# A two-layer perceiver block on one core: PE branch order, indexer, fill and score-ring order, and router weights by one tanh

## What was changed

Five things, cut to the core. The two bodies of the branch change places. In sublayer 2 the products `iw` and `V` move to bank 4 and ahead of the index products, key chunk 7 moves behind them on each engine, and 28 fillers become 10. In the fill the filler stands at later tiles. In the loop the tile of every fourth step is scored one step earlier, ahead of `sum_rows`, so that the product with the maxima takes its ring slot one tile later from the third unit on. Both routers take the two greatest logits first and get the weights 0.5 + 0.5 tanh(gap / 2) and 0.5 - 0.5 tanh(gap / 2); the GELU tables are loaded ahead of the layer norm's copy.

```diff
     for m in range(TILES):
-        if m >= S_FILL - 2 and (m - S_FILL + 2) % 8 == 0:
+        if m in (S_FILL - 2, S_FILL + 6):
             order.append(("max", (m - S_FILL + 2) // 8))
+        elif m > S_FILL + 7 and (m - S_FILL - 7) % 8 == 0:
+            order.append(("max", (m - S_FILL + 1) // 8))
         order.append(("tile", m))
...
# ScalarE
-            key_hi(7)
             for r in range(2):
                 act.wait_ge(sem("hs_ps"), r + 1)
...
                                bias=w("wC", bias)).then_inc(sem("qk_b"), 1)
+            key_hi(7)
...
+            act.preload_act_table(ACT.Gelu_apprx_tanh)
             ln_turned(2, bank(4)[:, 0:256])
...
-            router_exp(0)
-            act.preload_act_table(ACT.Gelu_apprx_tanh)
+            def router_tanh(i):
+                act.wait_ge(sem("rt_gap"), i + 1)
+                act.activation(rt[:, i, 2:4], rt[:, i, 0:2], ACT.Tanh, scale=0.5).then_inc(sem("rt_tanh"), 1)
+
+            router_tanh(0)
...
+            act.preload_act_table(ACT.Gelu)
             ln_turned(5, bank(4)[:, 0:256])
-            router_exp(1)
-            act.preload_act_table(ACT.Gelu)
+            router_tanh(1)
...
# VectorE
             rotate(qr, bank(0), w("wC", "bq"), w("wC", "bqs"), t1, t2, w("cst", "cos"), w("cst", "sin"), "rotated")
-            key_rest(7)
             v.wait_ge(sem("iw_ps"), 1)
...
                                                idx[(i - 1) % 2][:, b, :], ALU.mult, ALU.add).then_inc(sem("idx"), 1)
+
+            key_rest(7)
...
+            def router_top(i, logits):
+
+                top = rt[:, i, 16:32].rearrange("p (b n) -> p b n", b=B)
                 for b in range(B):
+                    v.max(top[:, b, :], logits[:, b, :]).then_inc(sem("rt_top"), 1)
+                v.wait_ge(sem("rt_top"), 2 * i + 2)
+                v.tensor_tensor(rt[:, i, 0:2], top[:, :, 0], top[:, :, 1], ALU.subtract).then_inc(sem("rt_gap"), 1)
                 return top
+            def router_second(i):
+                v.wait_ge(sem("rt_tanh"), i + 1)
+                link(v.tensor_scalar(rt[:, i, 6:8], rt[:, i, 2:4], -0.5, 0.5, ALU.mult, ALU.add))
...
# TensorE
             query_key(0)
+            for b in range(B):
+                q = slice(128 * b, 128 * b + 128)
+                mm(bank(4)[:, 256 + IH * b:256 + IH * b + IH], hT[1][:, q], w("wC", "iw"))
+                ins = mm(bank(4)[:, q], hT[1][:, q], w("wC", "v"))
+            ins.then_inc(sem("iw_ps"), 1)
             pe.wait_ge(sem("index_T"), 3)
...
+            query_key(1)
             keys(7)
-            pe.wait_ge(sem("k_res"), 8)
-            for b in range(B):
...
-            ins.then_inc(sem("iw_ps"), 1)
-            query_key(1)
             pe.wait_ge(sem("rotated"), 1)
...
-            awake(28, to=2, cols=256)
+            awake(10, to=2, cols=256)
...
-            for b in range(B):
-                ins = mm(bank(7)[:, 8 * b:8 * b + 8], hT[2][:, 128 * b:128 * b + 128], w("wD", "r"))
-            ins.then_inc(sem("router_ps"), 1)
             for c in range(FC):
                 mm(hidden2(c), w("wD", "w1")[:, 128 * c:128 * c + 128],
                    hT[2][:, :]).then_inc(sem("hidden_ps"), 1)
+                if c == 1:
+                    for b in range(B):
+                        ins = mm(bank(7)[:, 8 * b:8 * b + 8], hT[2][:, 128 * b:128 * b + 128], w("wD", "r"))
+                    ins.then_inc(sem("router_ps"), 1)
...
                     if 1 <= m < G:
                         stack_queries(m)
+                    elif m >= G:
                         awake(1, to=6)
...
-                    if m < TILES:
+                    if m < TILES and (n < 4 or n % 4 != 3):
                         score(m)
...
                     if at >= 4 and at % 4 == 0:
+                        if m + 2 < TILES:
+                            score(m + 2)
                         sum_rows(at // 4 - 1)
...
-            with pe.If(any_masked != 0):
+            with pe.If(any_masked == 0):
+                wide_attention(False)
+            with pe.Else():
                 wide_attention(True)
-            with pe.Else():
-                wide_attention(False)
```

More of the change, by code:

```diff
@@ L517, in _ @@
             act.activation(aT, bank(1)[:, 0:256], ACT.Copy).then_inc(sem("turned"), 1)
+            act.preload_act_table(ACT.Gelu_apprx_tanh)
             ln_turned(2, bank(4)[:, 0:256])
-            def router_exp(i):
-                act.wait_ge(sem("rt_max"), i + 1)
-                for b in range(B):
-                    act.activation(rt[:, i, 8 * b:8 * b + 8], rt[:, i, 16 + 8 * b:24 + 8 * b], ACT.Exp,
-                                   bias=rt[:, i, 32 + b:33 + b],
-                                   accum_out=rt[:, i, 34 + b:35 + b]).then_inc(sem("rt_exp"), 1)
-            router_exp(0)
-            act.preload_act_table(ACT.Gelu_apprx_tanh)
+            def router_tanh(i):
+                act.wait_ge(sem("rt_gap"), i + 1)
+                act.activation(rt[:, i, 2:4], rt[:, i, 0:2], ACT.Tanh, scale=0.5).then_inc(sem("rt_tanh"), 1)
+            router_tanh(0)
             for c in range(FC):
@@ L652, in with_bias @@
                                 ALU.add).then_inc(sem("xb"), 1)
+            link(v.memset(rt[:, 1, 48:64], GONE))
             v.wait_ge(sem("ld_x"), 16)
@@ L776, in _ @@
             rotate(qr, bank(0), w("wC", "bq"), w("wC", "bqs"), t1, t2, w("cst", "cos"), w("cst", "sin"), "rotated")
-            key_rest(7)
             v.wait_ge(sem("iw_ps"), 1)
-            v.tensor_tensor(iw[:, :, :], bank(7)[:, 256:256 + B * IH].rearrange("p (b h) -> p b h", b=B),
+            v.tensor_tensor(iw[:, :, :], bank(4)[:, 256:256 + B * IH].rearrange("p (b h) -> p b h", b=B),
                             row("b_iw").unsqueeze(1).to_broadcast([128, B, IH]), ALU.add).then_inc(sem("iw"), 1)
-            v.tensor_tensor(V, bank(7)[:, 0:256].rearrange("p (b d) -> p b d", b=B),
+            v.tensor_tensor(V, bank(4)[:, 0:256].rearrange("p (b d) -> p b d", b=B),
                             row("a0_bv").unsqueeze(1).to_broadcast([128, B, D]), ALU.add).then_inc(sem("V"), 1)
@@ L837, in _ @@
             v.tensor_scalar(flag[:, :], flagf[:, :], 0.0, None, ALU.is_lt).then_inc(sem("flag"), 1)
[L839 to L846, removed]
@@ L848, in router_top @@
-            def router_top(i):
-                v.wait_ge(sem("rt_exp"), 2 * i + 2)
-                link(v.reciprocal(rt[:, i, 68:70], rt[:, i, 34:36]))
-                for b in range(B):
-                    ins = v.tensor_scalar(rt[:, i, 36 + 8 * b:44 + 8 * b], rt[:, i, 8 * b:8 * b + 8],
-                                          rt[:, i, 68 + b:69 + b], None, ALU.mult)
-                    ins.then_inc(sem("rt_p"), 1)
-                for b in range(B):
[L856 to L861, removed]
-                return top
+            def router_top(i, logits):
+                top = rt[:, i, 16:32].rearrange("p (b n) -> p b n", b=B)
+                for b in range(B):
+                    v.max(top[:, b, :], logits[:, b, :]).then_inc(sem("rt_top"), 1)
+                v.wait_ge(sem("rt_top"), 2 * i + 2)
+                v.tensor_tensor(rt[:, i, 0:2], top[:, :, 0], top[:, :, 1], ALU.subtract).then_inc(sem("rt_gap"), 1)
+                return top
@@ L870, in _ @@
-            link(v.tensor_reduce(rt[:, 0, 78:80], rt[:, 0, 74:78].rearrange("p (b n) -> p b n", b=B), AX.X, ALU.add))
+            router_top(0, bank(7)[:, 0:16].rearrange("p (b n) -> p b n", b=B))
+            router_second(0)
+            link(v.tensor_scalar(rt[:, 0, 4:6], rt[:, 0, 2:4], 0.5, 0.5, ALU.mult, ALU.add))
+            link(v.tensor_tensor(rt[:, 0, 8:10], rt[:, 0, 4:6], rt[:, 0, 6:8], ALU.add))
             for b in range(B):
-                v.scalar_tensor_tensor(XB[2][:, b, :], row("f0_b2"), rt[:, 0, 78 + b:79 + b], X[2][:, b, :],
+                v.scalar_tensor_tensor(XB[2][:, b, :], row("f0_b2"), rt[:, 0, 8 + b:9 + b], X[2][:, b, :],
@@ L876, in _ @@
             for b in range(B):
-                v.scalar_tensor_tensor(X[3][:, b, :], part2(b), rt[:, 0, 78 + b:79 + b],
+                v.scalar_tensor_tensor(X[3][:, b, :], part2(b), rt[:, 0, 8 + b:9 + b],
                                        XB[2][:, b, :], ALU.mult, ALU.add).then_inc(sem("x_ready"), 1)
@@ L1009, in _ @@
             v.wait_ge(sem("router_ps"), 2)
-            router(1, bank(7)[:, 256:272].rearrange("p (b n) -> p b n", b=B))
-            top = router_top(1)
-            link(v.memset(top[:, :, 2:8], -1.0))
+            logits = rt[:, 1, 32:48].rearrange("p (b n) -> p b n", b=B)
+            link(v.tensor_tensor(logits, bank(7)[:, 256:272].rearrange("p (b n) -> p b n", b=B),
+                                 row("f1_rb").unsqueeze(1).to_broadcast([128, B, NE]), ALU.add))
+            top = router_top(1, logits)
+            pair = rt[:, 1, 48:64].rearrange("p (b n) -> p b n", b=B)
+            link(v.tensor_copy(pair[:, :, 0:2], top[:, :, 0:2]))
```

(29 more changed lines are left out.)

## The computation

```python
def router_weights(logits):            # 8 experts, the two greatest
    p = softmax(logits); tp, ti = top_k(p, 2)
    return tp / tp.sum(), ti

x += bidaf_attention(ln(x), ctx)                    # 1: max, softmax and products with ctx
h = ln(x)                                           # 2: sparse self attention
index = sum_h relu(iq_h @ ik.T) * iw_h              #    4 index heads
keep = top_k(index, 32)                             #    32 keys a query
x += softmax(rope(q) @ rope(k).T / sqrt(D), keep) @ v @ w_o.T
h = ln(x)                                           # 3: feed-forward
x += (gelu_tanh(h @ w1 + b1) @ w2 + b2) * sum(router_weights(h @ router_w))
x += cross_attention(ln(x), ctx, mask)              # 4: 16 heads of 8, 2048 keys, masked where mask == 0
x += rope_attention(ln(x))                          # 5: 16 heads of 8, 128 keys
h = ln(x)                                           # 6: mixture of 8 experts, 64 wide each
x += sum_e w_e * (gelu(h @ W1_e + b1_e) @ W2_e + b2_e)   # w = router_weights(h @ router_w + router_b)
```

## The kernel as it stood

| | us |
|---|---|
| median of 3 runs | 241.46 (240.93 to 242.4) |
| profiled execution, its own time | 242.65 |
| span of its profile | 240.9 |
| busy: PE / DVE / ACT / POOL | 205.0 / 151.4 / 126.4 / 43.7 |
| chain that ended last: PE 47%, issue 24%, ACT 8%, DVE 7%, POOL 7%, DMA 5% | |

### Its profile

One profiled execution on the slowest core, in us unless ns is written; L12 is line 12 of the kernel. 1 busy time (PEld: TensorE's weight loads), 2 busy tenths in 40 slices (PEclk: granted clock), 3 DMA queues, 4 the chain that ended last, 5 costly groups with the idle time before them and its releaser, 6 DMA issues.

```text
span 240.9 us, 4873 instructions
## 1 busy us (share of the span) xinstructions
PE 205.0 (85%) x1909; PEld 129.3 (54%) x1909; DVE 151.4 (63%) x364; ACT 126.4 (52%) x211; POOL 43.7 (18%) x109
## 2 busy tenths in 40 slices
PE   5979997799940899699999999999999688898875
PEld 4537885598530644345555555555554345465555
DVE  2575637396461028978888888888881237874360
ACT  2155435243170123467888888888889501483150
POOL 4001506230103000111111111111111014930100
PEclk9999999889996599959999999999999979999997
DMA  6999991076874000002532425100000000000000
GB/s 193 338 304 371 415 393 72 3 259 121 152 147 127 4 3 1 0 3 44 90 71 64 86 48 117 22 0 3 3 1 3 3 0 0 0 0 3 0 0 22
DMA packets 6480, 20.97 MB, mean 87 GB/s; under 512 B 1180, under 2 KB 2084, under 8 KB 5420
## 3 DMA queue, kind: packets, MB, share of 16 engines
q1 hardware_dynamic: 5880, 19.61, 29.2%
q10 hardware_dynamic: 576, 1.02, 1.2%
HBM read 17.35 MB, written 3.28 MB: 86 GB/s over the span
## 4 chain that ended last, share of the span: by engine, by line
PE 47%; issue 24%; ACT 8%; DVE 7%; POOL 7%; DMA 5%; POOLq 0%; SPq 0%; ACTq 0%; DVEq 0%
PE psum L1040 45%; DMA rows<-in_rows 4%; POOL ctxT L397 3%; ACT PT L579 3%; DVE pmx L905 3%; ACT P L564 2%; PE psum L1088 1%; DVE pm L684 1%; DMA first<-in_first 1%; DVE kres L669 1%; POOL rstd L338 1%; POOL kst L413 1%; POOL PT L361 1%; PE psum L1046 1%; ACT rt L525 1%
## 5 line engine op out<-in xcount | busy, mean ns | idle before, releaser
L905 DVE TENSOR_REDUCE pmx<-psum 128x1 f32<-128x512 f32 x128 | 79.6, 683 | 13.2 <-PE psum L1040 13.1
L579 ACT ACTIVATE PT<-psum 128x1024 f32<-128x1024 f32 x64 | 65.3, 1026 | 7.7 <-PE psum L1040 4.8
L1040 PE MATMUL psum<-kst,qs 51*128 51x512 bf16 x128 | 41.0, 394 | 1.7 <-DVE pmx L905 1.6
L1040 PE MATMUL psum<-PT,vext 128*32 128x256 f32 x512 | 42.0, 402 | 0.1
L1040 PE MATMUL psum<-qs,kst 51*128 51x128 bf16 x512 | 39.4, 222 | 0.0
L1040 PEld LDWEIGHTS psum<-qs,kst 51*128 51x128 bf16 x512 | 27.3, 96 | 2.6 <-ACT PT L579 1.6
L1040 PE MATMUL psum<-sel,identb 128*128 128x256 bf16 (+1 forms) x129 | 25.3, 329 | 0.0
L1040 PEld LDWEIGHTS psum<-kst,qs 51*128 51x128 bf16 x128 | 11.9, 94 | 24.4 <-DVE pmx L905 9.4
L381 POOL CAST mt<-nmx 128x2 bf16<-128x2 f32 x16 | 3.1, 193 | 92.3 <-DVE nmx L899 92.3
L1040 PE MATMUL psum<-wB,ctxT 128*128 128x128 f32 x64 | 10.2, 322 | 8.8 <-issue 8.8
L1040 PEld LDWEIGHTS psum<-sel,identb 128*128 128x128 bf16 x129 | 13.3, 104 | 6.5 <-issue 3.1
(11 more groups left out here) (217 smaller groups left out, 309.3 us busy)
## 6 DMA issues: line engine op xcount, KB each, us to landing
k_stack_dram<-kparts SPq DMA_DIRECT2D x6, 512.0 KB, 5.7
kst<-k_stack_dram SPq DMA_DIRECT2D x16, 192.0 KB
ctxT<-in_ctxT SPq DMA_DIRECT2D x4, 512.0 KB, 6.4
kst<-in_mask SPq DMA_DIRECT2D x2, 1024.0 KB, 11.9
kst<-k_stack_dram SPq DMA_DIRECT2D x16, 128.0 KB
kst<-k_stack_dram SPq DMA_DIRECT2D x16, 64.0 KB
sel<-in_sel SPq DMA_DIRECT2D x1, 768.0 KB, 8.9
rows<-in_rows ACTq DMA_DIRECT2D x1, 583.5 KB, 9.6
```

Source lines behind the costliest of these rows:

```text
L579: act.activation(pt_ring[:, n % 4, :], bank(2 + 2 * (n % 2), 2), ACT.Exp, scale=DH ** -0.5).then_inc(sem("p3"), 1)
L905: v.tensor_reduce(pmx[:, u % 4, e, c:c + 1], ring_ps("tile", m), AX.X, ALU.max).then_inc(sem("s_red"), 1)
L1040: return pe.matmul(o, lhsT, rhs, start=start, stop=stop, **kw)
```

## On the chip

Change in run time: -5.5%.

The changed kernel takes 228.16 us (median of 4, 227.88 to 228.91), the kernel before 241.55 us beside it: ratio 0.9448, 95% interval 0.941 to 0.9486, so 13.4 us by the medians and 5.5% by the ratio. The span of the profile fell from 240.9 to 226.2 us, 14.7 us; the two profiled executions took 242.65 and 227.94 us, which are 14.7 us apart as well.

A forecast was written before the change was run, and what follows sets the result against it. TensorE was taken to bound most of the span, with the waits around it counting where the change acts; branch 3, indexer 3, routers 1.8, loop and fill 3 sum to about 11 us gained: 231.5 us, range 226 to 237.

The forecast's parts named there:

- the main mechanism: Start of the cross attention: with the path without a mask first, no taken branch; about 8.3 us go.
- the branch: Both ends of the cross attention: 8.3 us gained at the start, jump and clock paid at the end, net about 3 us.
- the fill: Fill ahead of the loop: 1 us gained for the fillers taken out of it.
- the loop: Loop over units: VectorE's 0.64 us wait per unit could give up to 8 us; 2 us counted.
- the indexer: Sublayer 2: top-k about 2 us earlier, and 10 fillers no longer hold up the second softmax; sum 3 us.
- the unexplained stop: After the first feed-forward: TensorE does nothing for 8.75 us, with no releaser in the profile.
- I take 2 us of the gap as the register load and the compare, which stay: Gap of 8.75 us at the branch: 2 us of it were held to remain after the change.
- 5 us there: End of the cross attention: cost put on the short path's jump over the masked body, DMA being quiet by then.
- 0.5 us for the clock: Behind the jump at the end of the cross attention: 0.5 us lost to a lower clock.
- its rival: End jump costs 8.75 us plus slow clock, reordered ring stalls the loop 0.6 us per unit: 245 us; chance of slower 0.03.
- The routers: Both routers: table load of 1.28 us moves into idle time; 0.8 us at the first, 1 us at the last.

## Review

### Why the prediction was right, and where it was not

The forecast was 231.5 us (226 to 237), and 228.16 us was measured. The direction, the range and the main mechanism held. The sizes of four terms did not, and one of them had the wrong sign. That the total landed in the range is in part luck: by the traces the branch and the fill gave 7.5 us more than forecast, the loop and the indexer 5.4 us less.

**The main cause: the taken branch ahead of the cross attention.** The prediction held that the path without a mask is reached by a taken branch and that this is what the unexplained stop is. So it was: TensorE jumped over the masked body to far code and stood still for 8.75 us, and its clock fell to half, so that the next 16 matmuls took 3.79 us, not 2.04. With the path of these inputs first, TensorE goes on after 0.20 us and the norm is turned 10.8 us sooner; that stretch is the largest part of the 13.4 us. Shown by three runs: the two bodies put back in the changed kernel gave a gap of 10.42 us, a span 9.5 us longer and a ratio of 0.973, by which it is 6.8 us slower than the changed kernel; the branch kept in the kernel before, still taken, but over one matmul instead of the masked body, left a gap of 0.34 us and took 10.6 us off (ratio 0.9563); the key loads held back until after the branch left 3.45 us of the 8.75 (ratio 0.9763). So the cost is the fetch of a far target, and loads in flight lengthen it. The fetch itself is in the traces: one packet of 16 KB on the queue of instructions, which started to move 5.9 us after TensorE stopped and 1.0 us with the loads held back, took 1.3 and 0.9 us, and let TensorE go on 1.6 us later in both; with the short jump and in the changed kernel there is no such packet at the branch. This is the stall that the Trainium skill, "Runtime: NRT & Kernel Launch", section "Instruction fetch mechanics", tells of: a taken branch to code outside the window held on chip must wait for a DMA fetch; the traces agree, with 0.34 us to a near target and 2.94 to 10.42 us to a far one. So it is the start of the fetch that the loads put off, far more than its transfer; what exactly it waits for is open, as loads went on moving while it did and behind it.

**The branch's net, forecast 3 us, was 8.5 us (10.8 less 2.3): the term that was mis-sized most.** Two steps of it missed. "I take 2 us of the gap as the register load and the compare, which stay": they take no more than 0.20 us. The Trainium skill, "Advanced Engine Details and Errata", section "Control Flow Timing", puts a compare and branch at about 108 ns; the 0.20 us, with the flag's load in them, are in keeping with it. The other step is "5 us there" for the jump that now ends the short path, plus 0.5 us for the clock: the transposes there came 2.15 us after VectorE in place of 0.06, and with the clock 2.34 us were given back up to the next norm. The argument for a cheaper jump there (quiet DMA engines) was right, and should have carried further: the jump takes 2.94 us there, of which VectorE's own work covers a part. It can be more. With the bodies exchanged alone in the old kernel TensorE stopped a second time three matmuls behind the jump, for 2.20 us, until a second block of instructions was there, and 4.5 us were given back up to the next norm, so that this exchange alone brought 4.7 us (ratio 0.9805).

**The loop, forecast 2 us gained, costs 1.9 us: the wrong sign.** The prediction read the 0.64 us for which VectorE waits once per unit (a pair of heads in one batch) as something that the new order would in part fill. The order split the gap in two, 0.50 and 0.20 us, and cut short the run of reductions that followed each other without a pause. A unit went from 5.58 to 5.74 us, a quarter of the 0.6 us per unit that the prediction gave its rival. With the old order of the loop put back in the changed kernel the kernel took 226.55 us (ratio 0.9317), so the change would be better without it.

**The fill (the fillers moved from behind the first score tiles to behind the later ones), forecast 1 us, gave 1.2 us and then 1.8 us more** that the prediction had not counted: before, TensorE worked only 0.39 to 0.79 of each microsecond from 97 to 101 us (the last of these tiles, without fillers, and the start of the loop), and then ran at half clock from 102 to 108 us, which stretched one unit from 5.6 to 7.03 us. The page showed it ahead of the change, as the second 5 in the row PEclk, and the prediction did not use it. With the old fill put back in the changed kernel the clock fell again, the unit took 7.12 us, and the ratio rose from 0.9448 to 0.9709.

**The indexer, forecast 3 us, gave 1.55 us.** The top-k did start 2.56 us earlier, about as forecast (2 us), but the logits came late: GpSimd handles the low part of key chunk 7 ahead of the key rotation, as before, and VectorE's share of that chunk, moved behind the index sum, now reaches it only at 48.14 us. And the prediction held that the ten fillers left would no longer hold the transposes up; they ran at half clock, took 2.34 us and held up the transposes by 0.85 us. This is read from the traces alone.

**The routers, forecast 1.8 us, gave 0.97 and 1.03 us**, by the table load moved into idle time and the shorter chain on VectorE; also from the traces alone.

**The last 1.6 us of the span** are 16 matmuls of 3.68 us in the profile before and 2.05 us after, at half and at full clock. Of the six variants of the two kernels that were profiled, five showed half clock in that place whatever was changed, so this is not claimed for the change. The spans differ by more than the medians since the profiled execution before was 1.1 us above its median.

### What to carry to other kernels

Put the body that really runs first, so that the branch is not taken, and see to it that the jump which skips the other body falls where no loads are in flight; a gap of "issue" behind a branch, with nothing released, is the mark to look for. Better still is a skipped body that is short. Keep TensorE's fillers for the stretches that have little work, since a clock lost in a thin stretch is paid in the dense one behind it; and where an engine already runs back to back, moving work ahead of its one gap may only break the run.

### What the runs showed of the hardware

- Behind a far taken branch TensorE stood still for 10.42, 8.75 and 3.45 us in three placements of the same jump, while the DMA engines moved 134, 118 and 5 GB/s; behind a taken branch over one matmul it was 0.34 us, behind one not taken 0.20 us.
- In these gaps one packet of 16 KB moved on the queue of instructions: it started 7.1, 5.9 and 1.0 us after TensorE stopped, took 1.8, 1.3 and 0.9 us, and TensorE went on 1.6 us after it. At the jump at the end of the changed kernel, with quiet DMA engines, these were 0.3, 1.2 and 1.5 us.
- A second stop of 2.20 us followed three matmuls behind a far jump, in one build (the bodies exchanged alone) and not in the next (the whole change), with the same jump; it ended 1.5 us after a second packet of instructions.
- Behind 3.45 us without TensorE work the granted clock was half, and 16 matmuls took 3.78 us, as they did (3.79 us) behind 8.75 us. In the changed kernel the clock fell during the jump of 2.94 us at the end and was back only at 186 us (0.77 over 177 to 181 us, 0.50 over 181 to 186).
